# Logit weights loaded ahead of the edge lists, broadcasts on ScalarE's queue, W_dst scaled on GpSimd

## The chip, the cores and the metric

The kernel runs on one core of one Trainium2 chip. The metric is the device time of one execution in microseconds. Before the change it is 1759.82 us, the median of 3 runs (1759.77 to 1760.47).

## The reference

One layer of a graph network on 6250 nodes of 512 features with 100000 edges sorted by their target, followed by a mixture-of-experts layer with one expert per node. Cut to the part that the change touches:

```
h        = layernorm(x)                                   # 6250 x 512
feat_src = (h @ W_src + b_src).reshape(N, 8, 64)
feat_dst = (h @ W_dst + b_dst).reshape(N, 8, 64)
feat_v   =  h @ W_val + b_val
el       = sum over f of feat_src * attn_l                # N x 8
er       = sum over f of feat_dst * attn_r                # N x 8
e        = leaky_relu(el[src] + er[dst]); softmax of e over the edges of a target;
x        = x + segment_sum(feat_v[src] * softmax)
x        = x + gate * expert_ffn(layernorm(x))            # top 1 of 8 experts
```

`feat_src` and `feat_dst` are used for nothing but `el` and `er`. So the kernel never forms them: `el = h @ A + a` with `A[:, head] = sum over f of W_src[:, head, f] * attn_l[head, f]`, a 512x8 matrix, and the same for `er`. The products are taken elementwise over the whole 512x512 weight (here called attending) and then summed over each head's 64 columns (folding).

## The kernel before

The program is a row of phases, each a block of its own that begins when the one before it has ended on every engine: preparation, messages over the edges, node update, routing, expert layer. Only `prepare_phase` (L120) is changed, and in it only what stands ahead of and at the very start of the loop over the 49 node tiles of 128 rows.

What the preparation does for each tile: VectorE takes the moments of the rows (`normalise`, L271: statistics L274, a small carrying instruction L110, aggregation L276), ScalarE takes the root (`root`, L369), VectorE the reciprocal (L279) and the normalised tile `xn` (L281); TensorE turns it in four 128x128 transposes (L430), ScalarE copies it out of PSUM (`copy`, L374), TensorE multiplies it by `w.proj`, 16 matmuls 264 columns wide (`project`, L438); VectorE adds the bias and writes the row (`evacuate`, L286, L288), SyncE stores it (L188). `w.proj` holds W_val in its first 512 columns and the two folded logit matrices in the last 16; `w.bias` holds b_val and the two folded logit biases in the same way.

What stands ahead of the loop:

- SyncE issues, in this order (L190 to L207): the two edge lists, copied from DRAM to DRAM into padded lists; the four broadcasts of `attn_l`, `attn_r`, `b_src` and `b_dst` over 128 partitions; a wait for GpSimd's two pads and the two tails that they fill; `W_src`, `W_dst`; tiles 0 and 1 of x; the broadcast of `b_val`; `W_val`; tile 2; then a wait until both lists and both tails have landed, and the load of the target list `dst_i` into SBUF. Tile 3 follows from the loop (L209).
- GpSimd makes four index ramps and the two pads, and then waits for `tiles_ready` (L230), which VectorE gives in step 6 of the loop.
- VectorE makes constants, waits for all four small broadcasts and W_src (L328, L329), then `attend(0)`, `attend(1)`, `normalise` of tile 0, `fold(0)`, `fold(1)` (which gives `proj_ready`), `normalise` of tile 1, and enters the loop (L327 to L338). `attend` is 4 products of 128x512 for the weight (L262) and 1 for the bias (L263); `fold` is 4 sums for the weight (L268) and 1 for the bias (L269).
- TensorE turns tile 0, waits for W_val with b_val (`values_in`) and for `proj_ready` (L461, L462), turns tile 1, and starts `project(0)`.
- ScalarE waits for the moments of tile 0.

Each engine's instructions are in the order in which the code is written; a wait holds up all that stands behind it on that engine. Inside the loop, VectorE uses the target list in step 1 (`find_starts`, L290).

Of the kernel before, what the change touches and what calls it, by code (L numbers as in the profile page):

```python
# [8 lines left out]
ALU = mybir.AluOpType  # L9
ACT = mybir.ActivationFunctionType  # L10
AX_X = mybir.AxisListType.X
RMAX = bass.bass_isa.ReduceOp.max

P = 128
N = 6250
E = 100000
D = 512
KC = D // P
H = 8
# [45 lines left out]
def wait(eng, sem, value):  # L65

    if not isinstance(value, int) or value > 0:
        eng.wait_ge(sem, value)
# [51 lines left out]
def prepare_phase(nc, c, w, x, table, src, dst, W_src, b_src, W_dst, b_dst, W_val, b_val, attn_l, attn_r, src_pad, dst_pad,  # L120
# [4 lines left out]
    with ExitStack() as ctx:  # L125
        sb, ps, sem = tensors(nc, ctx, "prp")
# [38 lines left out]
        attn_in, src_w_in, dst_w_in, values_in = sem("attn_in"), sem("src_w_in"), sem("dst_w_in"), sem("values_in")  # L165
# [14 lines left out]
        def _(sp):  # L180
            def load(i, r):
                wait(sp, xn_ready, i - 3)
                n = NLAST if isinstance(i, int) and i == NT - 1 else P
                sp.dma_start(xt[0:n, r], x[bass.ds(i * P, n), :]).then_inc(x_in[r], 16)
# [4 lines left out]

            sp.dma_start(src_pad[0:E].rearrange("(a b) -> a b", b=800), src.rearrange("(a b) -> a b", b=800)).then_inc(padded, 16)  # L190
            sp.dma_start(dst_pad[0:E].rearrange("(a b) -> a b", b=800), dst.rearrange("(a b) -> a b", b=800)).then_inc(padded, 16)
            for i, a in enumerate((attn_l, attn_r)):
                sp.dma_start(w.attn[:, i], a.rearrange("(o h) f -> o (h f)", o=1).broadcast_to([P, D])).then_inc(attn_in, 16)
            for i, b in enumerate((b_src, b_dst)):
                sp.dma_start(w.blog[:, i], b.rearrange("(o n) -> o n", o=1).broadcast_to([P, D])).then_inc(attn_in, 16)
# [3 lines left out]
            sp.dma_start(w.wlog[:, 0], W_src.rearrange("(k p) n -> p k n", p=P)).then_inc(src_w_in, 16)  # L199
            sp.dma_start(w.wlog[:, 1], W_dst.rearrange("(k p) n -> p k n", p=P)).then_inc(dst_w_in, 16)  # L200
            load(0, 0)
            load(1, 1)
            sp.dma_start(w.bias[:, 0:D], b_val.rearrange("(o n) -> o n", o=1).broadcast_to([P, D])).then_inc(values_in, 16)
            sp.dma_start(w.proj[:, :, 0:D], W_val.rearrange("(k p) n -> p k n", p=P)).then_inc(values_in, 16)
# [18 lines left out]
        def _(pool):  # L223
# [5 lines left out]
            pool.memset(pad[:, 1], FAR).then_inc(pads_ready, 1)  # L229
            pool.wait_ge(tiles_ready, 1)  # L230
# [7 lines left out]
        def _(dve):  # L238
            link = Chain(dve, ordered)
# [19 lines left out]
            def attend(i):  # L259

                for k in range(KC):
                    dve.tensor_tensor(w.wlog[:, i, k], w.wlog[:, i, k], w.attn[:, i], ALU.mult)  # L262
                link(dve.tensor_tensor(w.blog[:, i], w.blog[:, i], w.attn[:, i], ALU.mult))  # L263

            def fold(i):

                for k in range(KC):
                    dve.tensor_reduce(w.proj[:, k, D + i * H:D + (i + 1) * H], w.wlog[:, i, k].rearrange("p (h f) -> p h f", h=H), AX_X, ALU.add)  # L268
                return dve.tensor_reduce(w.bias[:, D + i * H:D + (i + 1) * H], w.blog[:, i].rearrange("p (h f) -> p h f", h=H), AX_X, ALU.add)  # L269
# [58 lines left out]
            dve.wait_ge(attn_in, 64)  # L328
            dve.wait_ge(src_w_in, 16)  # L329
            attend(0)  # L330
            dve.wait_ge(dst_w_in, 16)
            attend(1)
            normalise(0, 0, 0)
            fold(0)
            fold(1).then_inc(proj_ready, 1)
            normalise(1, 1, 0)
            dve.wait_ge(proj_ready, 1)
# [28 lines left out]
        def _(act):  # L366
            def root(i, s):
                act.wait_ge(moments, i + 1)
                act.activation(std[:, s], mv[:, s, 1:2], ACT.Sqrt, bias=c.eps[:, 0:1]).then_inc(std_ready, 1)  # L369
# [27 lines left out]

            root(0, 0)
# [1099 lines left out]
```

## Time and profile before

| | |
|---|---|
| time, median of 3 | 1759.82 us |
| profiled execution: its time, its span | 1756.76 us, 1754.5 us |
| granted TensorE clock, mean over the span | 0.906 |
| busy over the span: PE, DVE, POOL, ACT | 84%, 73%, 55%, 30% |
| PE busy from 0 to 34 us, from 34 to 244 us | 2.19 us, 201.16 us |

The span is the time from the first to the last instruction of one profiled execution; its own time is 2.26 us longer, and the median of the runs shown is 3.06 us above that. PE is TensorE, DVE is VectorE, ACT is ScalarE, POOL is GpSimd, SP is SyncE; a name with q behind it is the queue of that engine on which DMAs are issued. A busy share over the whole span says little here, as the phases have different limits: the change has to be read in the first 34 us, and what follows has to be asked only whether it moves as a whole.

### The profile page before, as it was taken

To read this page: it belongs to the slowest core of one execution; us is meant where nothing else is said; L and a number is where in the kernel's file an instruction comes from. 1 tells how busy PE (TensorE), PEld (TensorE's weight loads), DVE (VectorE), ACT (ScalarE), POOL (GpSimd) and SP (SyncE) were. 2 spreads that over 40 slices of the span, in tenths; PEclk is the share of its full clock that TensorE was granted. 3 is DMA by queue.
4 is the path that set the end of the run, shared out by engine and by line. 5 is a ranking of instruction groups with operands and counts; after the bars stand their busy time and mean duration, and the time that the engine had idled before them with its cause. 6 is when DMAs were issued, how large, how long until landed. Compare 5 with 4: busy or idle time off the path is not lost. (4 is left out here: it accounts for less than half of the span.)

```text
span 1754.5 us, 40495 instructions
## 1 busy us (share of the span) xinstructions
PE 1475.3 (84%) x8584; PEld 1199.5 (68%) x8585; DVE 1288.4 (73%) x3475; ACT 531.8 (30%) x2033; POOL 959.5 (55%) x1087
## 2 busy tenths in 40 slices
PE   2999949888898888888888878988886994799996
PEld 2888837667676677767667667766676994566664
DVE  5756658888787788878878778788767998455553
ACT  0231112222222222222223223333228992122221
POOL 0300037777777777777777777777740003444442
PEclk9999978999999899989999999999895555899998
DMA  5443348777888888888888888888859987433331
GB/s 165 149 133 133 133 148 246 239 236 241 242 244 247 243 249 243 245 248 250 254 256 255 247 254 254 269 254 261 253 160 287 288 276 259 147 123 119 122 117 41
DMA packets 136684, 374.15 MB, mean 213 GB/s; under 512 B 23344, under 2 KB 27442, under 8 KB 136204
## 3 DMA queue, kind: packets, MB, share of 16 engines
q0 software_dynamic: 75968, 250.03, 47.9%
q1 hardware_dynamic: 53036, 95.10, 16.4%
q10 hardware_dynamic: 7488, 27.27, 4.5%
q14 instruction: 170, 1.39, 0.2%
q8 instruction: 22, 0.36, 0.1%
HBM read 320.29 MB, written 54.70 MB: 214 GB/s over the span
## 5 line engine op out<-in xcount | busy, mean ns | idle before, releaser
L567 POOL DMA_INDIRECT msg_rows<-node_table,msg_index x832 | 796.6, 957 | 237.8 <-issue 222.9
L838 PE MATMUL msg_ps_sum<-msg_message,msg_hot 128*128 128x260 f32 x3328 | 835.7, 405 | 35.1 <-DVE msg_message L626 29.5
L838 PEld LDWEIGHTS msg_ps_sum<-msg_message,msg_hot 128*128 128x128 f32 x3328 | 645.4, 200 | 140.9 <-issue 40.1
L626 DVE TENSOR_TENSOR msg_message<-msg_rows,msg_ps_chain 128x2048 f32<-128x2048 f32 x208 | 473.1, 2274 | 0.2 <-issue 0.2
L740 ACT COPY msg_stage<-logit 128x48 bf16 x832 | 190.6, 231 | 169.6 <-issue 101.6
L823 PEld LDWEIGHTS msg_ps_chain<-msg_stage,msg_hotT 128*128 128x128 bf16 x2496 | 86.6, 96 | 172.5 <-issue 144.7
L823 PE MATMUL msg_ps_chain<-msg_stage,msg_hotT 128*128 128x16 bf16 x2496 | 93.5, 170 | 120.5 <-ACT msg_stage L740 106.0
L608 DVE TENSOR_SCALAR msg_hot<-lane,step_dst 128x128 f32<-128x128 f32 x832 | 186.5, 294 | 0.0
L438 PE MATMUL prp_ps_v<-proj,prp_xT 128*128 128x264 f32 x784 | 183.9, 388 | 0.0
L746 ACT ACTIVATE msg_ps_chain<-msg_z 128x32 f32<-128x32 f32 x208 | 41.8, 201 | 464.2 <-DVE msg_z L620 338.6
L438 PEld LDWEIGHTS prp_ps_v<-proj,prp_xT 128*128 128x128 f32 x784 | 146.4, 192 | 22.8
L617 DVE TENSOR_TENSOR msg_z<-msg_rows,msg_ps_chain 128x32 f32<-128x32 f32 x208 | 38.1, 183 | 138.5 <-issue 96.8
L1272 POOL DMA_INDIRECT out<-ffn_yo,nodes x56 | 56.8, 1014 | 118.2 <-DVE ffn_yo L1300 115.9
L1144 POOL TENSOR_SCALAR rou_place<-lane,rou_row_of 128x128 bf16<-128x128 f32 x14 | 15.6, 1133 | 180.6 <-DVE rou_row_of L1187 180.6
L1362 PE MATMUL ffn_ps_h<-w,ffn_xT 128*128 x448 | 107.2, 382 | 4.0 <-ACT ffn_xT L1332 3.4
L1377 PE MATMUL ffn_ps_y<-w,ffn_hT 128*128 x224 | 105.4, 593 | 0.6 <-ACT ffn_hT L1337 0.6
L1034 ACT ACTIVATE upd_rst<-upd_agg,upd_den 128x64 f32<-128x64 f32 x392 | 98.8, 337 | 8.7 <-DVE upd_den L981 8.7
L1299 DVE TENSOR_TENSOR ffn_yo<-ffn_ps_y,b2b 128x512 f32<-128x512 f32 x56 | 38.7, 692 | 74.4 <-PE ffn_ps_y L1377 74.4
L1362 PEld LDWEIGHTS ffn_ps_h<-w,ffn_xT 128*128 128x128 f32 x448 | 81.1, 191 | 14.4 <-issue 5.4
L1077 PEld LDWEIGHTS upd_ps_r<-upd_wr,upd_xT 128*128 128x128 f32 x392 | 89.6, 334 | 0.0
L558 POOL MEMSET msg_junk<- 1x9 f32 x1 | 0.1, 98 | 156.8 <-POOLq L125 156.8
L1077 PE MATMUL upd_ps_r<-upd_wr,upd_xT 128*128 128x8 f32 x392 | 84.0, 344 | 0.0
(187 smaller groups left out, 1312.3 us busy)
## 6 DMA issues: line engine op xcount, KB each, us to landing
msg_dst_wide<-dst_rows ACTq DMA_DIRECT2D x52, 512.0 KB
msg_rows<-node_table,msg_index POOLq DMA_INDIRECT x832
node_table<-prp_row SPq DMA_DIRECT2D x49, 260.0 KB, 2.0
sums<-msg_out SPq DMA_DIRECT2D x49, 260.0 KB
upd_agg<-sums SPq DMA_DIRECT2D x49, 260.0 KB, 3.6
x_rows<-upd_row SPq DMA_DIRECT2D x49, 257.0 KB, 3.7
prp_xt<-in_x SPq DMA_DIRECT2D x48, 256.0 KB, 2.7
upd_xt<-in_x SPq DMA_DIRECT2D x48, 256.0 KB, 4.4
```

Source lines behind the costliest of these rows:

```text
L438: ins = pe.matmul(ps_v[s][:, half, 0:PROJ // 2], xT[:, s, k * P:(k + 1) * P], w.proj[:, k, half * (PROJ // 2):(half + 1) * (PROJ // 2)], s ...
L567: pool.indirect_dma_start(out=rows[:, r, j], out_offset=None, in_=table, in_offset=bass.IndirectOffsetOnAxis(ap=index[:, r, j:j + 1], axis ...
L608: ins = dve.tensor_scalar(hot[:, q, j], c.lane[:, :], c.step_dst[:, bass.ds(g * G + j, 1)], None, ALU.is_equal)
L626: dve.tensor_tensor(message[:, b, :, 0:D].rearrange("p g (h f) -> p g h f", h=H), rows[:, q, :, 0:D].rearrange("p g (h f) -> p g h f", h=H ...
L740: ins = act.copy(stage[:, b, j].rearrange("p a l -> p (a l)"), c.logit3[:, bass.ds(at, 6 * H)])
L823: ins = pe.matmul(ps_er[e][:, j], hotT[:, e, j], stage[:, b, j, part], start=part == 0, stop=part == 2)
L838: ins = pe.matmul(ps_sum[:, half * BANK:][:, bass.ds(at, SUM // 2)], hot[:, q, j], message[:, q % 2, j, half * (SUM // 2):(half + 1) * (SU ...
L1034: ins = act.activation(rst[:, s, h * HD:(h + 1) * HD], agg[:, r, h * HD:(h + 1) * HD], ACT.Identity, scale=den[:, s, h:h + 1])
L1077: ins = pe.matmul(ps_r[s][:, :], xT[:, s, k * P:(k + 1) * P], wr[:, k], start=k == 0, stop=k == KC - 1)
L1272: pool.indirect_dma_start(out=y, out_offset=bass.IndirectOffsetOnAxis(ap=c.nodes[:, t:t + 1], axis=0), in_=yo[:, t % 2], in_offset=None, b ...
L1362: ins = pe.matmul(ps_h[:, s], xT[:, s, k * P:(k + 1) * P], f.w1[:, k, bass.ds(e * HID, HID)], start=k == 0, stop=k == KC - 1)
L1377: ins = pe.matmul(ps_y[s][:, :], hT[:, s, k * P:(k + 1) * P], f.w2[:, k, bass.ds(e * D, D)], start=k == 0, stop=k == HC - 1)
```

## The change

SyncE issues W_src first, then tile 0, W_dst, W_val, tile 1, and only then the edge lists, their tails and tile 2. The five broadcasts (`attn_l`, `attn_r`, `b_src`, `b_dst`, `b_val`) move from SyncE to ScalarE's queue, ahead of its first instruction, and each of the first four has a semaphore of its own. GpSimd, between its pads and its wait for `tiles_ready`, multiplies the four parts of W_dst by `attn_r` and then the two logit biases. VectorE multiplies only W_src, folds it, normalises tile 0, waits for GpSimd's products, folds W_dst, gives `proj_ready`, normalises tile 1 and folds the two biases after that.

```diff
--- before.py
+++ after.py
@@ -162,7 +162,9 @@
         ps_c, ps_l = ps_e[0][:, 0:NT], ps_e[0][0:NT, NT:NT + 1]
         ps_b = [ps_e[1][0:1, 0:512], ps_e[0][0:1, 64:64 + STEPS + 1 - 512]]
         made, pads_ready, padded, dst_in = sem("made"), sem("pads_ready"), sem("padded"), sem("dst_in")
-        attn_in, src_w_in, dst_w_in, values_in = sem("attn_in"), sem("src_w_in"), sem("dst_w_in"), sem("values_in")
+        attn_in, blog_in = [sem(f"attn_in{i}") for i in range(2)], [sem(f"blog_in{i}") for i in range(2)]
+        src_w_in, dst_w_in, values_in = sem("src_w_in"), sem("dst_w_in"), sem("values_in")
+        dst_attended, blog_attended = sem("dst_attended"), sem("blog_attended")
         proj_ready = sem("proj_ready")
         counted, summed, tiles_ready = sem("counted"), sem("summed"), sem("tiles_ready")
         passed_ready, brow_done, brow_ready = sem("passed_ready"), sem("brow_done"), sem("brow_ready")
@@ -187,21 +189,16 @@
                 sp.wait_ge(row_ready, i + 1)
                 sp.dma_start(table[bass.ds(i * P, P), :], row[:, s, 0:ROW]).then_inc(row_out[s], 16)
 
+            sp.dma_start(w.wlog[:, 0], W_src.rearrange("(k p) n -> p k n", p=P)).then_inc(src_w_in, 16)
+            load(0, 0)
+            sp.dma_start(w.wlog[:, 1], W_dst.rearrange("(k p) n -> p k n", p=P)).then_inc(dst_w_in, 16)
+            sp.dma_start(w.proj[:, :, 0:D], W_val.rearrange("(k p) n -> p k n", p=P)).then_inc(values_in, 16)
+            load(1, 1)
             sp.dma_start(src_pad[0:E].rearrange("(a b) -> a b", b=800), src.rearrange("(a b) -> a b", b=800)).then_inc(padded, 16)
             sp.dma_start(dst_pad[0:E].rearrange("(a b) -> a b", b=800), dst.rearrange("(a b) -> a b", b=800)).then_inc(padded, 16)
-            for i, a in enumerate((attn_l, attn_r)):
-                sp.dma_start(w.attn[:, i], a.rearrange("(o h) f -> o (h f)", o=1).broadcast_to([P, D])).then_inc(attn_in, 16)
-            for i, b in enumerate((b_src, b_dst)):
-                sp.dma_start(w.blog[:, i], b.rearrange("(o n) -> o n", o=1).broadcast_to([P, D])).then_inc(attn_in, 16)
             sp.wait_ge(pads_ready, 2)
             sp.dma_start(src_pad[E:EPAD].rearrange("(o n) -> o n", o=1), pad[:, 0]).then_inc(padded, 16)
             sp.dma_start(dst_pad[E:EPAD].rearrange("(o n) -> o n", o=1), pad[:, 1]).then_inc(padded, 16)
-            sp.dma_start(w.wlog[:, 0], W_src.rearrange("(k p) n -> p k n", p=P)).then_inc(src_w_in, 16)
-            sp.dma_start(w.wlog[:, 1], W_dst.rearrange("(k p) n -> p k n", p=P)).then_inc(dst_w_in, 16)
-            load(0, 0)
-            load(1, 1)
-            sp.dma_start(w.bias[:, 0:D], b_val.rearrange("(o n) -> o n", o=1).broadcast_to([P, D])).then_inc(values_in, 16)
-            sp.dma_start(w.proj[:, :, 0:D], W_val.rearrange("(k p) n -> p k n", p=P)).then_inc(values_in, 16)
             load(2, 2)
             sp.wait_ge(padded, 64)
             sp.dma_start(dst_i[:, :, :], dst_pad.rearrange("(p j e) -> p j e", j=FC, e=P)).then_inc(dst_in, 16)
@@ -227,6 +224,14 @@
             pool.iota(count_i[:, :], pattern=[[1, STEPS + 1]], base=0, channel_multiplier=0).then_inc(made, 1)
             pool.memset(pad[:, 0], 0).then_inc(pads_ready, 1)
             pool.memset(pad[:, 1], FAR).then_inc(pads_ready, 1)
+            pool.wait_ge(attn_in[1], 16)
+            pool.wait_ge(dst_w_in, 16)
+            for k in range(KC):
+                ins = pool.tensor_tensor(w.wlog[:, 1, k], w.wlog[:, 1, k], w.attn[:, 1], ALU.mult)
+            ins.then_inc(dst_attended, 1)
+            for i in range(2):
+                pool.wait_ge(blog_in[i], 16)
+                pool.tensor_tensor(w.blog[:, i], w.blog[:, i], w.attn[:, i], ALU.mult).then_inc(blog_attended, 1)
             pool.wait_ge(tiles_ready, 1)
             for which, pad_rows in enumerate((src_pad, dst_pad)):
                 for ch in range(SCH):
@@ -256,17 +261,24 @@
                 for j in range(WORD):
                     dve.memset(bits[:, :, j:j + 1], float(1 << j))
 
-            def attend(i):
+            def attend_src():
 
                 for k in range(KC):
-                    dve.tensor_tensor(w.wlog[:, i, k], w.wlog[:, i, k], w.attn[:, i], ALU.mult)
-                link(dve.tensor_tensor(w.blog[:, i], w.blog[:, i], w.attn[:, i], ALU.mult))
+                    ins = dve.tensor_tensor(w.wlog[:, 0, k], w.wlog[:, 0, k], w.attn[:, 0], ALU.mult)
+                link(ins)
 
             def fold(i):
 
                 for k in range(KC):
-                    dve.tensor_reduce(w.proj[:, k, D + i * H:D + (i + 1) * H], w.wlog[:, i, k].rearrange("p (h f) -> p h f", h=H), AX_X, ALU.add)
-                return dve.tensor_reduce(w.bias[:, D + i * H:D + (i + 1) * H], w.blog[:, i].rearrange("p (h f) -> p h f", h=H), AX_X, ALU.add)
+                    ins = dve.tensor_reduce(w.proj[:, k, D + i * H:D + (i + 1) * H], w.wlog[:, i, k].rearrange("p (h f) -> p h f", h=H), AX_X, ALU.add)
+                return ins
+
+            def fold_biases():
+
+                dve.wait_ge(blog_attended, 2)
+                for i in range(2):
+                    ins = dve.tensor_reduce(w.bias[:, D + i * H:D + (i + 1) * H], w.blog[:, i].rearrange("p (h f) -> p h f", h=H), AX_X, ALU.add)
+                link(ins)
 
             def normalise(i, r, turn):
                 s = r % 2
@@ -325,15 +337,15 @@
                 dve.tensor_copy(c.control[:, 0:NWORD], word[:, :])
 
             constants()
-            dve.wait_ge(attn_in, 64)
+            dve.wait_ge(attn_in[0], 16)
             dve.wait_ge(src_w_in, 16)
-            attend(0)
-            dve.wait_ge(dst_w_in, 16)
-            attend(1)
+            attend_src()
+            fold(0)
             normalise(0, 0, 0)
-            fold(0)
+            dve.wait_ge(dst_attended, 1)
             fold(1).then_inc(proj_ready, 1)
             normalise(1, 1, 0)
+            fold_biases()
             dve.wait_ge(proj_ready, 1)
             dve.wait_ge(values_in, 32)
 
@@ -395,6 +407,11 @@
                 out, ch = (c.step_src, c.step_dst)[n // SCH], n % SCH
                 act.copy(out[:, ch * P:(ch + 1) * P], ps_e[n % 2][:, 0:P]).then_inc(kept, 1)
 
+            for i, a in enumerate((attn_l, attn_r)):
+                act.dma_start(w.attn[:, i], a.rearrange("(o h) f -> o (h f)", o=1).broadcast_to([P, D])).then_inc(attn_in[i], 16)
+            for i, b in enumerate((b_src, b_dst)):
+                act.dma_start(w.blog[:, i], b.rearrange("(o n) -> o n", o=1).broadcast_to([P, D])).then_inc(blog_in[i], 16)
+            act.dma_start(w.bias[:, 0:D], b_val.rearrange("(o n) -> o n", o=1).broadcast_to([P, D])).then_inc(values_in, 16)
             root(0, 0)
             copy(0, 0)
             root(1, 1)
```

## Rows read from the trace of the kernel before

**Rows 1.** Busy time, clock, DMA share and GB/s in chosen stretches:
```profile
core 0: us, PE busy (x) PEld busy (x) DVE busy (x) ACT busy (x) POOL busy (x), PEclk, DMA share, GB/s
0.00:34.00 34.00, 2.19 (x9) 1.83 (x11) 18.62 (x63) 2.77 (x6) 2.49 (x10) 1.00 0.64 198
34.00:244.00 210.00, 201.16 (x1006) 169.99 (x1004) 126.18 (x371) 46.42 (x134) 15.84 (x18) 0.99 0.39 127
260.00:1300.00 1040.00, 887.77 (x5835) 724.25 (x5832) 841.74 (x2253) 290.75 (x1275) 801.17 (x921) 0.95 0.82 248
2.00:4.00 2.00, 0.00 (x0) 0.00 (x0) 1.86 (x11) 0.02 (x1) 1.15 (x3) 1.00 1.13 388
4.00:12.00 8.00, 0.00 (x0) 0.00 (x0) 0.60 (x20) 0.00 (x0) 0.00 (x0) 1.00 0.69 154
12.00:20.00 8.00, 0.00 (x0) 0.00 (x0) 3.56 (x6) 0.00 (x0) 0.00 (x0) 1.00 1.04 381
```

**Rows 2.** Who waited for whom, 0 to 45 us: us in total, times, longest:
```profile
PE prp_ps_t L430 <- DVE prp_xn L281: 31.8, 2, 24.9
...
DVE wlog L262 <- DMA wlog<-in_L_gnn_W_src: 11.7, 1, 11.7
```

**Rows 3.** Instructions in order, 16 to 44 us: start, us, engine, line, count:
```profile
16.41 2.50 DVE L262 TENSOR_TENSOR wlog<-wlog,attn 128x512 f32<-128x512 f32 x4 [11.69 <-DMA wlog<-in_L_gnn_W_src]
18.82 0.68 DVE L263 TENSOR_TENSOR blog<-blog,attn 128x512 f32<-128x512 f32 x1
...
22.67 0.70 DVE L274 BATCH_NORM_STATS2 prp_stats<-prp_xt 128x6 f32<-128x512 f32 x1
...
24.72 2.46 DVE L268 TENSOR_REDUCE proj<-wlog 128x8 f32<-128x512 f32 x4
...
27.10 0.68 DVE L269 TENSOR_REDUCE bias<-blog 128x8 f32<-128x512 f32 x1
...
30.66 0.69 DVE L274 BATCH_NORM_STATS2 prp_stats<-prp_xt 128x6 f32<-128x512 f32 x1
...
32.24 0.55 DVE L281 TENSOR_SCALAR prp_xn<-prp_xt,prp_mv,prp_rstd 128x512 f32<-128x512 f32 x1
...
33.81 5.26 PE L438 MATMUL prp_ps_v<-proj,prp_xT 128*128 128x264 f32 x16
...
39.93 0.69 DVE L274 BATCH_NORM_STATS2 prp_stats<-prp_xt 128x6 f32<-128x512 f32 x1
...
43.93 0.16 DVE L292 CAST prp_firsts<-prp_dst_i 112x7 f32<-112x7 int32 x1
```

**Rows 4.** The same view, SyncE's queue alone, 0 to 60 us:
```profile
0.74 0.62 SPq L190 DMA_DIRECT2D src_pad<-in_src  x1
...
2.03 0.58 SPq L193 DMA_DIRECT2D attn<-in_L_gnn_attn_l  x1
...
6.32 1.46 SPq L200 DMA_DIRECT2D wlog<-in_L_gnn_W_dst  x1
```

**Rows 5.** DMA issues of 0 to 40 us: KB each, us from issue to landing:
```profile
wlog<-in_L_gnn_W_dst SPq DMA_DIRECT2D x1, 1024.0 KB, 12.7
...
prp_dst_i<-dst_pad SPq DMA_DIRECT2D x1, 392.0 KB, 12.1
src_pad<-in_src SPq DMA_DIRECT2D x1, 390.6 KB
...
attn<-in_L_gnn_attn_l SPq DMA_DIRECT2D x1, 256.0 KB, 5.5
```

**Rows 6.** GpSimd's groups by line and shape: busy us, mean ns of one:
```profile
L564 POOL TENSOR_TENSOR msg_junk<-msg_junk 1x1 f32<-1x1 f32 x104 | 19.4, 186 | 2.2 <-ACT msg_index L726 0.5
L1144 POOL TENSOR_SCALAR rou_place<-lane,rou_row_of 128x128 bf16<-128x128 f32 x14 | 15.6, 1133 | 180.6 <-DVE rou_row_of L1187 180.6
...
L227 POOL IOTA prp_count_i<- 128x833 int32 x1 | 0.8, 814 | 0.0
...
L224 POOL IOTA prp_lane_i<- 128x128 int32 x1 | 0.2, 232 | 0.4 <-POOLq L1489 0.4
```

## The prediction

> **What bounds the kernel now.** Read the stretches first [rows 1]: from 34 to 244 us TensorE is busy for 201.16 of 210 us, so the tile loop of the preparation goes at TensorE's pace. From 0 to 34 us it is busy for 2.19 us. The waits [rows 2] say why: two waits of TensorE for `xn`, 31.8 us together, and ahead of them 11.7 us in which VectorE waits for W_src. The phases that follow begin when the preparation has ended. So one time carries the argument: the start of `project(0)` at 33.81 us [rows 3]. What comes off it comes off the end, if the loop keeps its pace and nothing that the loop takes in step 1 or 2 is late.
>
> The instructions in order [rows 3] give the chain up to it. W_src is there at 16.41. Ten products follow (five from 16.41 to 19.5, five more to 22.67), then tile 0's normalisation from 22.67 to 24.72 (2.05), two foldings of 2.46 + 0.68 less small overlaps, together 24.72 to 30.66 (5.94), tile 1's normalisation from 30.66 to 32.24 + 0.55 = 32.79 (2.13), and 1.02 us for turning tile 1 and beginning the first matmul.
>
> **How transfers go before.** Data flows from about 2.0 us on, 1.3 us after the first issue at 0.74 [rows 1, 4]. From 4 to 12 us only 154 GB/s move, against 381 from 12 to 20 [rows 1]. The slow stretch is where the four small broadcasts are served: they are 1024 KB or 1.05 MB, the first lands at 2.03 + 5.5 = 7.5 us [rows 4, 5]. 1.05 MB at 154 GB/s are 6.8 us, at 381 they would be 2.75; so their excess is 4.1 us. Whether that belongs to broadcasts that run by themselves or to anything beside them the trace doesn't show, so the excess after the change lies between 0 and 4.1. How long after its last byte a transfer counts as landed: up to W_dst the queue held 2 x 390.6 + 4 x 256 + 2 x 1024 = 3853 KB = 3.95 MB. By 12 us 2 x 0.388 + 8 x 0.154 = 2.01 MB had moved, the other 1.94 MB at 381 GB/s take until 17.1. W_dst landed at 6.32 + 12.7 = 19.0 [rows 4, 5], hence a lag of 1.9 us.
>
> **Part 1: the order of the loads.** With two queues I let the broadcasts take up to half of what moves until they are through. By W_dst's last byte the DMA engines have served W_src 1024, tile 0 256, W_dst 1024 and all five broadcasts 1280 KB: 3584 KB = 3.67 MB, at 381 GB/s 9.6 us. Landing of W_dst: 2.0 + 9.6 + 1.9 = 13.5 without the excess, 17.6 with all of it; I take the middle, 15.5, as half of what runs beside the broadcasts is now weights. For W_src: 1024 KB and as much again of broadcasts are 2.10 MB or 5.5 us, so it lands at 9.4 to 13.5, I take 11.4 (16.4 before). W_val follows W_dst by 1.05 MB / 0.381 = 2.8 us (18.3), tile 1 by 0.7 more (19.0).
>
> The Trainium skill (DMA: Bandwidth & Descriptors, Issuing engines are not separate DMA queues) says that DMAs begun by several engines run on the same 16 DMA engines and interleave, and that this saves only issue time. By it the second queue gives no bandwidth, and the full excess would stay: W_dst at 17.6, and a time 2.1 us above my forecast. The trace can't decide it, as only one queue has work in this stretch before.
>
> **Part 2: the products.** VectorE loses attend(1) (4 products, 2.50), both bias products (2 x 0.68), and both bias sums go behind tile 1's normalisation (2 x 0.68) [rows 3]. GpSimd gains six products of 128x512. None like it is in the trace. From below: an index ramp of 833 elements takes 814 ns and one of 128 takes 232 [rows 6], so 0.83 ns for an element that is only written; 512 elements are 0.42 us and with the 186 ns of a 1x1 tensor_tensor 0.6 us. From above: the tensor_scalar of 128 elements takes 1133 ns [rows 6], which less 186 is 7.4 ns an element, and 512 of them 4.0 us. A product reads two operands and writes one; I charge two passes at the ramp's rate, 2 x 0.42 + 0.19 = 1.03, and round up to 1.1, near the ramp, since the product too is one plain pass over a row without a scalar operand for each partition. Four for W_dst are 4.4 us (2.4 to 16).
>
> The Trainium skill (GPSIMD Engine Reference, Performance versus the Vector engine) measured 4497 ns for a float32 tensor_tensor add of 2048 columns, a quarter of which is an estimate of 1.1 us here; it speaks against the upper bound, and for a move that costs GpSimd more than the 0.68 us that VectorE took. No run here shows it.
>
> **The sum.** Chain through GpSimd: W_dst 15.5, products 4.4 (19.9), fold(1) 2.46 (22.4), normalisation of tile 1 2.13 (24.5), turning 1.02: `project(0)` at 25.5. Chain through VectorE: W_src 11.4, products 2.50, fold(0) 2.46, tile 0 2.05 (18.4, before the products are there at 19.9), fold(1) 2.46, 2.13, 1.02: 24.0. The later one counts: 25.5, which is 33.81 - 25.5 = 8.3 us earlier. With W_dst at 13.5 the gain is 10.3, at 17.6 it is 6.2.
>
> What is hidden. W_val and tile 1 (19.0) are needed at 22.4; cover 3.4 us. The two bias sums, 1.4 us, lie beside `project(0)`, which runs 5.26 us before VectorE has anything of it to add; their operands are ready at 19.9 + 2 x 1.1 = 22.1. ScalarE's five issues, at 0.58 each as on SyncE [rows 4] some 2.9 us, come ahead of a first root that is wanted at about 17. GpSimd is late by nothing: all six products end long before it gets the tile numbers, in step 6. The lists and tails, 0.80 MB, now move from 19.0 less the lag, and land at about 21.1; only then are `dst_i` and, behind it on SyncE, tile 3 issued. The list took 12.1 us to land before [rows 5], most of it behind 2 MB of others; now 0.40 MB and 0.26 MB are alone, some 1.3 + 1.7 + 1.9 us, landing by 26. Tile 3 was wanted at 39.93 and the list at 43.93 [rows 3]; 8.3 earlier are 31.6 and 35.6, so both keep over 5 us. Tile 2, issued behind the tails, lands by 22 and is wanted at about 26. If a cover were gone, each us of lateness would cost one.
>
> The profiled execution took 1756.76 us, its span 1754.5; a gain of 8.3 makes a span of 1746.2 and, off the median of 1759.82, 1751.5 us.
>
> **The rivals.**
> *A: the transfers come no earlier than before.* The broadcasts on a second queue hold W_dst back to its old 19.0, as if the excess and more of it stayed. For it: 154 GB/s over 8 us. Against: W_dst has 4.5 us of list and waiting less ahead of it. Then 19.0 + 4.4 + 5.6 = 29.0, gain 4.8: 1755.0.
> *B: GpSimd's products are slow.* This is the one on the other side. Place: the wait of VectorE ahead of fold(1), with tile 1's normalisation queued behind it and TensorE behind that. Price: at 4.0 us each, 15.5 + 16.0 + 5.6 = 37.1, a loss of 3.3: 1763.1; with W_dst at 17.6 a loss of 5.4. It decides from (33.81 - 5.6 - 15.5) / 4 = 3.2 us a product on. For it: the 1133 ns for only 128 elements. Against: the ramp of 833 elements in 814 ns.
> *C: the head start is lost further on.* The loop then has TensorE 96% busy, and a later phase of 1040 us runs at a granted clock of 0.95 [rows 1]. If the low clock falls at other places, some us go either way; a full loss gives 1759.8. For it: the clock isn't steady. Against: later phases contain no term of time since the start, and no transfer of the head reaches into them.
> *D: W_dst and the products early.* If the ramp's single pass holds (0.6 us) and the excess goes, VectorE's chain decides: with W_src at 9.4 `project(0)` is at 22.0, unless W_val (16.3 without the excess) is late, a gain of 11.8: 1748.0.
>
> **How the numbers follow.** The forecast 66%, A 14%, B 6% (half of it within 3.5 us of the old time), C 6%, D 8%. The forecast's own range is its gain of 6.2 to 10.3, 1749.5 to 1753.6. D and nearly all of A come in with 1747.5 to 1756.0, which leaves out B, C and tails, under 2 in 10. A change of 0.2% (3.5 us) is about what can be told from none here. Forecast, A and D are faster by more, less some of A: 0.86. C and half of B are within: 0.09. The rest of B and worse: 0.05.
>
> **What would show it.** In the changed kernel: W_src landing at 11.4 and W_dst at 15.5; four products on GpSimd of 1.1 us, the last ending at about 20; VectorE waiting some 1.5 us ahead of fold(1), for GpSimd; `project(0)` at 25.5 with 16 matmuls of 5.3 us; no wait for tile 2, tile 3 or the list behind it; the block of messages beginning 8.3 us earlier, and the distance from there to the end unchanged. It is wrong if GpSimd's product takes over 3.2 us, if W_dst lands after 19, or if a load that now stands behind the lists ends a wait of VectorE in steps 0 to 2.

## The result, and the profile after

The changed kernel takes 1752.62 us, the median of 6 runs (1750.80 to 1753.28), against 1760.14 for the kernel before in the same comparison (6 runs, 1757.04 to 1761.60). The ratio is 0.9955 with a 95% interval of 0.9945 to 0.9965: 7.5 us faster, where 8.3 were forecast (1751.5). It lies in the stated range, and in the likeliest case's own range of 1749.5 to 1753.6.

The instructions in order of the changed kernel (start us, us, engine, line, count, and in brackets the idle time ahead and what ended it) answer [rows 3]:

```profile
0.74 0.44 SPq L192 DMA_DIRECT2D wlog<-in_L_gnn_W_src  x1
...
1.77 0.43 SPq L194 DMA_DIRECT2D wlog<-in_L_gnn_W_dst  x1
...
8.73 2.50 DVE L267 TENSOR_TENSOR wlog<-wlog,attn 128x512 f32<-128x512 f32 x4 [4.02 <-DMA wlog<-in_L_gnn_W_src]
...
11.27 2.47 DVE L273 TENSOR_REDUCE proj<-wlog 128x8 f32<-128x512 f32 x4
13.65 0.68 DVE L286 BATCH_NORM_STATS2 prp_stats<-prp_xt 128x6 f32<-128x512 f32 x1
...
15.23 0.55 DVE L293 TENSOR_SCALAR prp_xn<-prp_xt,prp_mv,prp_rstd 128x512 f32<-128x512 f32 x1
15.65 4.93 POOL L230 TENSOR_TENSOR wlog<-wlog,attn 128x512 f32<-128x512 f32 x4 [12.51 <-DMA wlog<-in_L_gnn_W_dst]
...
20.54 2.49 POOL L234 TENSOR_TENSOR blog<-blog,attn 128x512 f32<-128x512 f32 x2
20.61 2.46 DVE L273 TENSOR_REDUCE proj<-wlog 128x8 f32<-128x512 f32 x4 [4.84 <-POOL wlog L230]
...
23.00 0.68 DVE L286 BATCH_NORM_STATS2 prp_stats<-prp_xt 128x6 f32<-128x512 f32 x1
...
25.03 1.27 DVE L280 TENSOR_REDUCE bias<-blog 128x8 f32<-128x512 f32 x2
...
26.14 5.88 PE L455 MATMUL prp_ps_v<-proj,prp_xT 128*128 128x264 f32 x16
...
36.89 0.17 DVE L304 CAST prp_firsts<-prp_dst_i 112x7 f32<-112x7 int32 x1
```

Read it from the end. `project(0)` begins at 26.14, where it was 33.81: 7.67 us earlier. Ahead of it stand tile 1's normalisation and the folding of W_dst, and ahead of the folding VectorE has been idle for 4.84 us, released by GpSimd's product. GpSimd began at 15.65, released by W_dst. So the chain is W_dst, GpSimd, fold, tile 1, as the sum had it. The two bias sums at 25.03 end beside `project(0)`.

The DMA issues of the first 40 us (KB each, us from issue to landing) answer [rows 5]:

```profile
wlog<-in_L_gnn_W_src SPq DMA_DIRECT2D x1, 1024.0 KB, 7.9
wlog<-in_L_gnn_W_dst SPq DMA_DIRECT2D x1, 1024.0 KB, 13.7
...
prp_dst_i<-dst_pad SPq DMA_DIRECT2D x1, 392.0 KB, 3.7
...
bias<-in_L_gnn_b_val ACTq DMA_DIRECT2D x1, 256.0 KB, 14.7
```

W_src lands at 0.74 + 7.9 = 8.6 us, W_dst at 1.77 + 13.7 = 15.5 (16.3 and 19.0 before). The stretches answer [rows 1]; the last two numbers are the DMA share and GB/s:

```profile
4.00:12.00 8.00, 0.00 (x0) 0.00 (x0) 3.83 (x26) 1.28 (x1) 0.00 (x0) 1.00 0.96 317
...
26.00:236.00 210.00, 201.28 (x1004) 170.14 (x1002) 126.47 (x373) 46.61 (x135) 14.36 (x17) 1.00 0.39 124
```

From 4 to 12 us 317 GB/s move where it was 154, though only 145 from 2 to 4 us, where it was 388. The 210 us of the loop hold 201.28 us of TensorE work, as the 201.16 before: its pace has not changed.

The first instruction of the message phase stands, in order of time, in the kernel before and in the changed one at:

```profile
240.28 0.10 POOL L558 MEMSET msg_junk<- 1x9 f32 x1 [156.78 <-POOLq L125]
```

```profile
234.26 0.10 POOL L575 MEMSET msg_junk<- 1x9 f32 x1 [157.81 <-POOLq L125]
```

That is 6.02 us earlier, 1.65 less than the head gained, and the two spans differ by 4.0 only (1754.5 and 1750.5). These are single executions, and the profiled one of the kernel before is quicker than its median by 3.4 us (1756.76 against 1760.14). The tables behind the experiments show where the 1.65 us lie and how much of this is spread.

### The profile page after: what moved, and what is told of

It is laid out like the page before. It is cut to its first block and busy times, and to the rows that moved or that the text cites. A ratio compares the mean times of both kernels' runs of the same rounds, so it can differ in the third digit from the quotient of the medians.

```text
span 1750.5 us, 40495 instructions
## 1 busy us (share of the span) xinstructions
PE 1479.8 (85%) x8584; PEld 1204.4 (69%) x8585; DVE 1282.4 (73%) x3469; ACT 531.9 (30%) x2033; POOL 964.4 (55%) x1093
## 3 DMA queue, kind: packets, MB, share of 16 engines
q1 hardware_dynamic: 52316, 93.79, 16.3%
## 5 line engine op out<-in xcount | busy, mean ns | idle before, releaser
L1161 POOL TENSOR_SCALAR rou_place<-lane,rou_row_of 128x128 bf16<-128x128 f32 x14 | 15.6, 1133 | 183.9 <-DVE rou_row_of L1204 183.9
```

## The experiments

Theory 1 is the forecast's: what ends ahead of `project(0)` comes off the whole one for one, and the later of two chains sets it, W_dst with GpSimd's products or W_src with VectorE's work. Its rivals are in each expectation. In the diffs the broadcasts are shortened to their names.

**VectorE takes the products back.**

```diff
             (GpSimd)
-            pool.wait_ge(dst_w_in, 16)
-            for k in range(KC):
-                ins = pool.tensor_tensor(w.wlog[:, 1, k], w.wlog[:, 1, k], w.attn[:, 1], ALU.mult)
-            ins.then_inc(dst_attended, 1)
             for i in range(2):
+                pool.wait_ge(attn_in[i], 16)
...
             (VectorE)
-            dve.wait_ge(dst_attended, 1)
+            dve.wait_ge(attn_in[1], 16)
+            dve.wait_ge(dst_w_in, 16)
+            attend_weight(1)
```

> The changed kernel, but VectorE takes the four W_dst products itself, after tile 0's normalisation; GpSimd keeps the two bias products. Theory 1 (the load order earns the gain; VectorE waits 4.84 us for GpSimd's four products, which are 1.24 us each where VectorE takes 0.61): W_dst lands at 15.5, products 2.5, folding 2.46, tile 1 2.13, turning 1.0: project(0) at 23.8 instead of 26.1, time 2.3 us below the changed kernel, 9.8 below the kernel before. Rival (the split over two engines earns a part of the gain, so undoing it costs): project(0) later than 26.1 by up to the 2.5 us that VectorE takes on, time 1 to 2.5 us above the changed kernel.

Measured: 1749.80 us (6 runs) against 1759.82 for the kernel before in that comparison, ratio 0.9943 (0.9929 to 0.9956). In order of time:

```profile
15.72 2.50 DVE L263 TENSOR_TENSOR wlog<-wlog,attn 128x512 f32<-128x512 f32 x4
18.25 2.46 DVE L269 TENSOR_REDUCE proj<-wlog 128x8 f32<-128x512 f32 x4
...
23.78 5.45 PE L453 MATMUL prp_ps_v<-proj,prp_xT 128*128 128x264 f32 x16
```

`project(0)` is at 23.78, 2.36 us ahead of the changed kernel: theory 1 to a tenth, the rival is out. Once the loads come in the new order, moving the products to GpSimd costs 2.4 us. VectorE has nothing else to do in that time (it waited 4.84 us), and takes 2.50 us for what GpSimd does in 4.93. The intervals of the two ratios overlap (0.9945 to 0.9965 for the changed kernel), so the whole times alone don't settle it; the head of the trace does.

**The split alone, loads as before.**

```diff
             (SyncE: the order and the one queue of the kernel before, with the new semaphores)
+            lists; attn_l; attn_r; b_src; b_dst; tails; W_src; W_dst; tiles 0, 1; b_val; W_val
-            W_src; tile 0; W_dst; W_val; tile 1; lists; tails      (and five broadcasts on ScalarE's queue)
```

> The split of the products alone, with all loads in the order and on the queue of the kernel before. Theory 1: W_dst lands at 19.0 as before, GpSimd's products 4.9, folding 2.46, tile 1 2.13, turning 1.0: project(0) at 29.6, a gain of 4.2 us on the kernel before, though part of that is only the bias work moved behind. Rival (only the load order counts): project(0) at 33 or later, gain under 1 us.

Measured: 1754.87 us (6 runs), ratio 0.9972 (0.9958 to 0.9987).

```profile
19.30 4.93 POOL L235 TENSOR_TENSOR wlog<-wlog,attn 128x512 f32<-128x512 f32 x4 [16.16 <-DMA wlog<-in_L_gnn_W_dst]
...
23.03 1.49 DVE L298 TENSOR_SCALAR prp_xn<-prp_xt,prp_mv,prp_rstd 128x512 f32<-128x512 f32 x1
...
29.95 4.81 PE L455 MATMUL prp_ps_v<-proj,prp_xT 128*128 128x264 f32 x16
```

`project(0)` at 29.95, 3.9 us earlier than before, as theory 1 had it (29.6). The 4.93 us of GpSimd lie mostly beside VectorE's folding of W_src and tile 0, because the loads are late here. So the two parts of the change are not a sum of two gains: the split, with the bias work that went behind along with it, earns 3.9 us with late loads, and handing W_dst's products to GpSimd loses 2.4 with early ones. Most of the 3.9 is the bias work: four instructions of 0.68 us [rows 3] that VectorE no longer has ahead of `project(0)` are 2.7 us, which leaves an estimated 1.2 for the products; no run moves the one without the other. The middle row holds a surprise: the normalised tile takes 1.49 us beside GpSimd's products, and 0.55 elsewhere [rows 3].

**One queue, each broadcast just ahead of its use.**

```diff
             (SyncE)
+            attn_l
             W_src; tile 0
+            attn_r
             W_dst; W_val; tile 1
+            b_src; b_dst; b_val
             lists; tails
             (ScalarE)
-            attn_l; attn_r; b_src; b_dst; b_val
```

> The changed kernel with all five broadcasts back on SyncE's queue, each just ahead of its use: attn_l, W_src, tile 0, attn_r, W_dst, W_val, tile 1, b_src, b_dst, b_val, lists. Theory 1 (the engines serve both queues in turn, so broadcasts on a second queue delay the weights by their own bytes): up to W_dst 2816 KB instead of 3584, landing at 11.5 to 13 instead of 15.5, project(0) near 23.2, time 2.5 to 3 us below the changed kernel. Rival (the second queue fills time that one queue leaves idle, the 154 GB/s of the kernel before): W_dst at 15.5 or later, no gain or a loss of 1 to 3 us.

Measured: 1748.30 us (6 runs), ratio 0.9934 (0.9920 to 0.9948).

```profile
13.65 5.11 POOL L235 TENSOR_TENSOR wlog<-wlog,attn 128x512 f32<-128x512 f32 x4 [10.51 <-DMA wlog<-in_L_gnn_W_dst]
...
24.33 5.07 PE L455 MATMUL prp_ps_v<-proj,prp_xT 128*128 128x264 f32 x16
```

W_dst is there at 13.6 instead of 15.5, `project(0)` at 24.33 instead of 26.14. W_dst came 0.6 us later than the expectation's upper end and the head gained 1.8 us where some 3 were expected, but the direction is theory 1's. The second queue did not earn bandwidth here; it put broadcasts that nobody waits for in front of W_dst. One queue has 2816 KB up to W_dst where the two had 3584, and the 768 KB less are 2.1 us at 381 GB/s [rows 1] (an estimate), so the order of the bytes accounts for the gain. The Trainium skill (DMA: Bandwidth & Descriptors, Issuing engines are not separate DMA queues) has DMAs of several engines interleave on the same DMA engines; the trace agrees, with 1.9 us for W_dst as the price here. The slow stretch is there all the same, at the start, where attn_l is served ahead of W_src; attn_r, between two weights, shows none:

```profile
2.00:5.00 3.00, 0.00 (x0) 0.00 (x0) 2.46 (x29) 0.02 (x1) 1.15 (x3) 1.00 0.91 150
5.00:12.00 7.00, 0.00 (x0) 0.00 (x0) 2.97 (x5) 0.00 (x0) 0.00 (x0) 1.00 1.04 378
```

**The lists in front again, the broadcasts on ScalarE's queue.**

```diff
             (SyncE)
+            lists; tails
             W_src; tile 0; W_dst; W_val; tile 1
-            lists; tails
```

> The changed kernel with the edge lists and tails ahead of the weights again, broadcasts staying on ScalarE's queue. Theory 1: 0.80 MB ahead at about 0.4 MB/us put W_dst 2 us later, at 17.5; project(0) at 28.2, time 2 us above the changed kernel. Rival (the lists cost nothing, as broadcasts run beside them): W_dst at 15.5, project(0) at 26.1, the same time as the changed kernel.

Measured: 1756.18 us (8 runs), ratio 0.9976 (0.9965 to 0.9987).

```profile
16.86 2.50 DVE L267 TENSOR_TENSOR wlog<-wlog,attn 128x512 f32<-128x512 f32 x4 [12.14 <-DMA wlog<-in_L_gnn_W_src]
...
20.28 5.11 POOL L230 TENSOR_TENSOR wlog<-wlog,attn 128x512 f32<-128x512 f32 x4 [17.14 <-DMA wlog<-in_L_gnn_W_dst]
...
30.95 5.34 PE L455 MATMUL prp_ps_v<-proj,prp_xT 128*128 128x264 f32 x16
```

The lists cost more than their bytes: W_dst comes 4.6 us later than in the changed kernel, not 2, and even later than in the kernel before (19.0). Both sides of my expectation were too low. Of the head's 7.67 us, 4.8 hang on the place of the lists (30.95 against 26.14). The next experiment says where the surplus is from.

**No row is read by all.** The kernel before, with the four small broadcasts reading 128 different rows each.

```diff
-                sp.dma_start(w.attn[:, i], a.rearrange("(o h) f -> o (h f)", o=1).broadcast_to([P, D])).then_inc(attn_in, 16)
+                sp.dma_start(w.attn[:, i], W_val[i * P:(i + 1) * P, :]).then_inc(attn_in, 16)
...
-                sp.dma_start(w.blog[:, i], b.rearrange("(o n) -> o n", o=1).broadcast_to([P, D])).then_inc(attn_in, 16)
+                sp.dma_start(w.blog[:, i], W_val[(2 + i) * P:(3 + i) * P, :]).then_inc(attn_in, 16)
```

> The kernel before, with the four small broadcasts (one row of 2 KB read 128 times) replaced by loads of the same size that read 128 different rows of W_val; the logits so computed are not the layer's. If reading one row by all DMA engines is what made the stretch from 4 to 12 us slow (154 GB/s): 350 to 400 GB/s there, W_src at 12.3, W_dst at 14.9, project(0) 4 us earlier at 29.7. Rival (the start of the queue, or the lists ahead, make it slow): the same 154 GB/s, W_dst at 19.0.

Measured in one execution (1759.00 us). A stretch, and the first matmuls:

```profile
4.00:12.00 8.00, 0.00 (x0) 0.00 (x0) 0.60 (x20) 0.00 (x0) 0.00 (x0) 1.00 0.93 317
```

```profile
12.49 2.50 DVE L262 TENSOR_TENSOR wlog<-wlog,attn 128x512 f32<-128x512 f32 x4 [7.77 <-DMA wlog<-in_L_gnn_W_src]
...
29.90 5.62 PE L438 MATMUL prp_ps_v<-proj,prp_xT 128*128 128x264 f32 x16
```

As many bytes in the same order move at 317 GB/s instead of 154, W_src is there 3.9 us earlier, and `project(0)` is at 29.90 (29.7 expected). So 3.9 of the 4.1 us of excess go with the row that all partitions share. The single run is only 1.5 us below the median of the kernel before (1760.51), where the head gained 3.9; its message phase begins at 237.55, 2.7 us earlier.

How much of the excess is paid depends on what is served beside the broadcasts. Worked out as the prediction does it, from the bytes ahead of W_dst, 381 GB/s and a lag of 1.9 us, W_dst would land without any excess at 13.5 in the changed kernel, 11.5 in the one-queue kernel and 15.6 with the lists in front; it landed at 15.5, 13.6 and 20.2. The kernel before and the one with the lists in front pay it in full, the other two half. That weights alternating with the broadcasts are what saves the half is argued and not shown, as the one-queue kernel pays its 2 us for two broadcasts, nearly all of it at the first.

**The products halved, and then the tiles first.** On top of the one-queue kernel, GpSimd takes two parts of W_dst and VectorE two:

```diff
-            for k in range(KC):
+            for k in range(KC // 2):
                 ins = pool.tensor_tensor(w.wlog[:, 1, k], w.wlog[:, 1, k], w.attn[:, 1], ALU.mult)
...
+            dve.wait_ge(attn_in[1], 16)
+            dve.wait_ge(dst_w_in, 16)
+            attend_weight(1, range(KC // 2, KC))
             dve.wait_ge(dst_attended, 1)
```

> The one-queue kernel (broadcasts on SyncE just ahead of their use), with W_dst's products shared: GpSimd takes two of the four parts, VectorE the other two after tile 0's normalisation. Theory 1 (project(0) is set by the later of W_dst's products and VectorE's own work): GpSimd ends at 16.2, VectorE's two end at 17.3 instead of GpSimd's four at 18.8, so project(0) at 22.9 instead of 24.3, time 1.4 us below the one-queue kernel. Rival (the engines block each other when both read SBUF, so sharing gains nothing): the products end at 18.5 or later, project(0) at 24 or later.

Measured: 1750.36 us (4 runs) against 1760.51 of the kernel before in that comparison, ratio 0.9945 (0.9928 to 0.9963).

```profile
15.61 1.07 DVE L298 TENSOR_SCALAR prp_xn<-prp_xt,prp_mv,prp_rstd 128x512 f32<-128x512 f32 x1
16.61 1.28 DVE L272 TENSOR_TENSOR wlog<-wlog,attn 128x512 f32<-128x512 f32 x2
...
23.45 6.21 PE L458 MATMUL prp_ps_v<-proj,prp_xT 128*128 128x264 f32 x16
```

The head gained 0.9 us on the one-queue kernel (24.33), of 1.4 expected, half a microsecond of it lost in the normalised tile at 15.61 (1.07 for 0.55). On the whole time it is inconclusive: the intervals of the two kernels overlap.

Then both tiles of x go ahead of all loads and are normalised while W_src is on its way:

```diff
             (SyncE)
-            attn_l; W_src; tile 0; attn_r; W_dst; W_val; tile 1; b_src; b_dst; b_val
+            tile 0; tile 1; attn_l; W_src; attn_r; W_dst; W_val; b_src; b_dst; b_val
             (VectorE)
+            normalise(0, 0, 0)
+            normalise(1, 1, 0)
             dve.wait_ge(attn_in[0], 16)
             dve.wait_ge(src_w_in, 16)
             attend_weight(0, range(KC))
             fold(0)
-            normalise(0, 0, 0)
...
-            normalise(1, 1, 0)
             (TensorE)
             transpose(0, 0)
+            transpose(1, 1)
             pe.wait_ge(values_in, 32)
...
             (step 0 no longer turns tile 1)
```

> As the kernel with halved products, but x tiles 0 and 1 are loaded ahead of all else and normalised while W_src is on its way, TensorE turns both ahead of its wait for the weights, and b_src, b_dst and b_val follow W_val. Theory 1 (all that lies ahead of project(0) comes off the end one for one): W_src at 10.3, products 2.5, folding 2.46, two products 1.25, folding 2.46: 19.0; W_val and b_val landed by 19; project(0) at 19.3, 6.8 us before the changed kernel, time about 1745.5, 14 us below the kernel before. Rival (the loads become the bound, as W_val and b_val now land last, or tile 2 and the lists are late for the loop): project(0) at 22 or later, or a wait of VectorE for a load in steps 0 to 2, time within 3 us of the one-queue kernel (1748).

Measured: 1745.42 us (5 runs, 1742.66 to 1748.09), ratio 0.9918 (0.9904 to 0.9933).

```profile
13.39 2.93 POOL L235 TENSOR_TENSOR wlog<-wlog,attn 128x512 f32<-128x512 f32 x2 [10.24 <-DMA wlog<-in_L_gnn_W_dst]
14.47 2.40 DVE L272 TENSOR_TENSOR wlog<-wlog,attn 128x512 f32<-128x512 f32 x2
...
19.47 5.42 PE L458 MATMUL prp_ps_v<-proj,prp_xT 128*128 128x264 f32 x16 [8.65 <-DMA bias<-in_L_gnn_b_val]
```

`project(0)` at 19.47 (19.3 expected), 15.1 us off the kernel before and below the changed kernel beyond both intervals: the version that beats both. What ends TensorE's wait is now the broadcast of b_val, in the same moment in which the folding ends; the next microsecond would have to be taken from both. One of the rival's signs is there too: VectorE waits 0.60 us for tile 2 at 21.69, and the time is 2.9 us below the one-queue kernel's (3.6, each taken against its own comparison) where `project(0)` gained 4.9. That wait did not hold up TensorE, which was busy with `project(0)` until 24.9; whether the missing 1.3 to 2.0 us are spread these runs don't tell.

**GpSimd kept busy in the loop.** The changed kernel with 24 products on a tile of GpSimd's own, from 23 to 50 us:

```diff
+            pool.wait_ge(made, 5)
+            for n in range(24):
+                pool.tensor_tensor(own[:, :], own[:, :], own[:, :], ALU.mult).then_inc(own_done, 1)
+                pool.wait_ge(own_done, n + 1)
             pool.wait_ge(tiles_ready, 1)
```

> The changed kernel with 24 more products of 128x512 on GpSimd, on a tile of its own, in the time in which it only waited for the tile numbers (from 23 to some 55 us, inside the tile loop). It asks which instructions of VectorE are held up while GpSimd reads SBUF: in the kernels with the split, the normalised tile took 0.92 to 1.49 us beside GpSimd's products and 0.55 elsewhere. If GpSimd holds up VectorE's tensor_scalar on SBUF alone: L293 at 0.9 to 1.7 us beside the products, statistics, sums and the PSUM reading addition at their usual 0.69, 0.61 and 0.71; the loop, paced by TensorE, keeps its 4.0 us. If it holds up everything: statistics and additions grow too, and steps 0 to 5 take over 4.5 us each. If the long times had another cause: all at their usual values.

Measured in one execution: 1761.99 us.

```profile
36.59 1.01 DVE L310 CAST prp_firsts<-prp_dst_i 112x7 f32<-112x7 int32 x1
37.64 4.46 DVE L312 TENSOR_SCALAR prp_starts<-prp_ends,prp_firsts 112x49 bf16<-112x49 f32 x7
42.01 0.68 DVE L292 BATCH_NORM_STATS2 prp_stats<-prp_xt 128x6 f32<-128x512 f32 x1
...
43.58 0.98 DVE L299 TENSOR_SCALAR prp_xn<-prp_xt,prp_mv,prp_rstd 128x512 f32<-128x512 f32 x1
44.48 0.69 DVE L304 TENSOR_TENSOR prp_row<-prp_ps_v,bias 128x528 f32<-128x528 f32 x1
```

The conversion of 7 columns takes 1.01 us instead of 0.17, the seven comparisons 4.46 instead of 1.18, the normalised tile 0.98 instead of 0.55; the statistics (0.68) and the addition that reads PSUM (0.69) are as ever. So GpSimd holds up some of VectorE's instructions and not others, as the first case of the expectation has it, though it did not name the conversion. What it did not have is the price. Small instructions suffer most, and step 1, which holds them, made the time from `project(2)` to `project(3)` 9.45 us where the changed kernel has 4.60. TensorE, idle for 4.2 of the 4.8 us from 39.8 to 44.6, then ran `project(3)` at the lower of its two clocks (1.2 instead of 2.4 GHz, 0.50 in this stretch):

```profile
45.00:50.00 5.00, 5.00 (x15) 3.97 (x14) 2.44 (x7) 0.77 (x2) 4.67 (x5) 0.50 0.35 109
```

Its 16 matmuls took 6.00 us instead of 3.73, and `project(4)` followed after 6.27 us instead of 4.00. The message phase began 8.45 us later than in the changed kernel (242.71 against 234.26): 4.85 from VectorE's step 1, 2.27 from `project(3)` at the low clock, and 1.68 from the last two tiles, whose matmuls took 8.97 us instead of 7.29 at a low clock again; the rest, small and of either sign, takes 0.35 off.

The kernels side by side, from their profiles and runs:

| kernel | W_dst usable | `project(0)` | message phase | from one to the other | time, less the kernel before in its comparison |
|---|---|---|---|---|---|
| before | 19.0 | 33.81 | 240.28 | 206.5 | 0 |
| changed | 15.65 | 26.14 | 234.26 | 208.1 | -7.5 |
| VectorE products | 15.7 | 23.78 | 231.23 | 207.5 | -10.0 |
| split alone | 19.30 | 29.95 | 238.81 | 208.9 | -5.0 |
| one queue | 13.65 | 24.33 | 233.26 | 208.9 | -11.5 |
| lists in front | 20.28 | 30.95 | 238.15 | 207.2 | -3.6 |
| products halved | 13.92 | 23.45 | 231.73 | 208.3 | -10.2 |
| tiles first | 13.39 | 19.47 | 226.57 | 207.1 | -15.1 |
| no row read by all | 15.1 | 29.90 | 237.55 | 207.6 | -1.5 (one run) |

The loop from `project(0)` to the message phase took between 206.5 and 208.9 us in these single executions, with no order by kernel. Its differences lie in three places, in us:

| kernel | from the first matmul of `project(0)` to that of `project(1)` | VectorE's wait for a tile of x near the end | last 32 matmuls | all the rest |
|---|---|---|---|---|
| before | 5.53 | 2.86 | 7.29 | 190.8 |
| changed | 6.16 | 3.85 | 7.29 | 190.8 |
| VectorE products | 5.73 | 3.57 | 7.29 | 190.9 |
| split alone | 5.08 | 3.96 | 8.97 | 190.9 |
| one queue | 5.34 | 3.79 | 8.97 | 190.8 |
| lists in front | 5.61 | 3.37 | 7.29 | 190.9 |
| products halved | 6.48 | 3.65 | 7.29 | 190.9 |
| tiles first | 5.69 | 3.27 | 7.29 | 190.9 |
| no row read by all | 5.90 | 3.65 | 7.29 | 190.8 |

The wait in the kernel before and in the changed one, and the clock of the last matmuls in the one-queue kernel and in the changed one, are these rows:

```profile
226.83 0.69 DVE L274 BATCH_NORM_STATS2 prp_stats<-prp_xt 128x6 f32<-128x512 f32 x1 [2.86 <-DMA prp_xt<-in_x]
```

```profile
220.77 0.69 DVE L286 BATCH_NORM_STATS2 prp_stats<-prp_xt 128x6 f32<-128x512 f32 x1 [3.85 <-DMA prp_xt<-in_x]
```

```profile
221.00:226.00 5.00, 5.00 (x16) 3.96 (x15) 0.05 (x1) 0.56 (x1) 0.00 (x0) 0.66 0.14 53
```

```profile
223.00:228.00 5.00, 5.00 (x25) 4.35 (x26) 1.44 (x4) 0.59 (x1) 0.00 (x0) 1.00 0.14 53
```

So the 1.65 us that the changed kernel's loop took longer are 0.63 in the first step and 0.99 in that wait, and both are within what kernels with the same loop show. The two loops of 208.9 us hold 1.68 us of lower clock in the last 32 matmuls. The gain in time follows the gain at `project(0)` (7.7, 10.0, 3.9, 9.5, 2.9, 10.4, 14.3) one for one within 2.0 us, the single run of the last kernel within 2.4.

## Why the prediction was right, point by point

- *W_dst lands at 15.5.* It did, at 15.5, in the middle of 13.5 to 17.6. The excess was treated as unknown between none and all; one kernel without a shared row (3.9 of the 4.1 us gone) and one with the lists in front (all of it back) show that it is real and depends on what is served beside the broadcasts. That it came out at the middle is partly luck: the reason given for the half was an even share of the two queues, which the next point shows to be wrong. And the full excess, W_dst at 17.6, that the prediction worked out of the Trainium skill (DMA: Bandwidth & Descriptors, Issuing engines are not separate DMA queues) did not come.
- *W_src lands at 11.4.* It missed: 8.6, below the lower end of 9.4. The step that failed is the half share that I gave to the broadcasts, 2.10 MB ahead of W_src's landing. From 2 to 8 us SyncE's queue moved 1.18 MB and ScalarE's 0.54:

```profile
q1 hardware_dynamic: 590, 1.18, 60.0%
q10 hardware_dynamic: 290, 0.54, 26.8%
```

  (queue, packets, MB, share of the DMA engines.) The broadcasts had 31% of what moved. It changed nothing in the time, since VectorE's chain was not the later one, but VectorE's wait ahead of fold(1) came out at 4.84 us where 1.5 was forecast. The reader should note what this hid: with the true W_src VectorE stood idle long enough to do the products itself, and the forecast's own numbers (2.50 us for four products on VectorE, 4.4 on GpSimd) would have said that the move to GpSimd costs time. I never priced that variant.
- *A product on GpSimd takes 1.1 us.* 4.93 us for four, 1.23 each, 0.5 us more in the chain than the 4.4 charged. The size from two passes at the index ramps' rate was near, but no run shows that a product makes two passes, so that is a lucky hit as far as is known; the upper bound of 4.0 us from the comparison with a scalar operand was far off. By the Trainium skill (GPSIMD Engine Reference, Performance versus the Vector engine) the estimate was 1.1 us; the trace has 1.23.
- *project(0) at 25.5.* 26.14: 0.5 from the products and 0.1 from W_dst, which GpSimd used at 15.65. Turning tile 1 took its 1.02 (25.12 to 26.14).
- *Covers.* W_val and b_val landed by 3.44 + 14.7 = 18.1 (forecast 18.3 for W_val). The bias sums lay beside `project(0)`. The list's load was issued at 20.75 and landed 3.7 us later, at 24.5 (forecast by 26), and was read at 36.89. No load ended a wait of VectorE in steps 0 to 2.
- *The rivals.* A (transfers no earlier) and B (a product over 3.2 us) are out by the rows above. D's product of 0.6 us is out as well, while its early W_src came (8.6, where it had 9.4). C (the head start lost further on) isn't seen in the time: 7.5 of 7.7 us arrived. What of it was feared, a clock that falls elsewhere, shows as spread between single executions: 1.68 us at the end of the loop in two of the kernels, none in the changed one.
- *Signs that missed.* The message phase was to begin 8.3 us earlier and began 6.0 earlier; the distance from there to the end was to stay and grew by 2.0 us (1514.2 to 1516.2). In the executions of the other kernels, which have the same later phases, that distance is 1513.3 to 1519.7, so the 2.0 are within its spread.

## What to carry to other kernels

Ahead of a paced loop, work back from its first instruction to the transfer that starts each chain, and order the loads by that; what no chain waits for goes behind, on the same queue, since a second queue serves its unneeded bytes in between. Work moved to a slower engine pays only while the faster one is the later of the two: price the variant in which the idle engine does it itself, and price it again when the loads have moved. Put work that needs little data (here two tiles of x) in front of the load that everything else waits for.

## What the runs showed of the hardware

- While broadcasts of one 2 KB row to 128 partitions were served one behind the other, 154 GB/s moved from 4 to 12 us; with transfers of the same size from 128 rows in their place, which were through sooner and had the weights behind them, it was 317 GB/s (one execution). One broadcast at the head of the queue is enough for a slow stretch (150 GB/s from 2 to 5 us in the one-queue kernel); one between two weights shows none (378 GB/s from 5 to 12 us).
- While GpSimd works on a product, VectorE's product of two SBUF tiles (2.40 us for two instead of 1.28), its tensor_scalar from SBUF to SBUF (0.6 to 1.5 instead of 0.55) and its small conversion (1.01 instead of 0.17) are held up, a single instruction by up to about the length of one GpSimd product (1.23 us); statistics and an addition that reads PSUM are not. GpSimd is held up too (2.93 us for two instead of 2.48). The Trainium skill (SBUF — State Buffer, SBUF: two separate sides) calls the port pair shared by the two an exclusive lock held for the whole instruction, taken on VectorE's side by operations with two SBUF inputs or in a two-port mode; the trace agrees for the product of two tiles with the numbers above. That the tensor_scalar and the conversion run in such a mode is a reading of mine, not shown.
- The first 16 matmuls of `project(0)` took 4.8 to 6.2 us in kernels with the same work there, against 3.73 for each later tile, at a granted clock that the rows give as 1.00 throughout. The same 16 matmuls took 6.00 us at a granted clock of 0.50 in the kernel with GpSimd busy, so the lengths look like those of the lower clock; the rows don't show it, and the cause of that spread stays open. It makes up to 1.4 us of difference between single executions.
- TensorE's granted clock fell to 0.50 while it was idle for 4.2 of the 4.8 us from 39.8 to 44.6 us in the kernel with GpSimd busy, and was back at 1.00 from 52 us on. In three of the ten kernels it also fell in the last 32 matmuls of the loop, which then took 8.97 us instead of 7.29 (a granted clock of 0.66 over 5 us of them in the one-queue kernel).
